# Node table loops: TensorE transposes the next block ahead of the last block's table, and ScalarE takes a batch's square root at the end of its step

**Profiler page.** How to read it: one execution, slowest core, us unless ns; L and a number is a source line. 1 busy time by engine, 2 the same in 40 slices (tenths; PEclk the granted TensorE clock), 3 DMA queues, 4 the chain that set the end, 5 groups by cost and what they waited for, 6 DMA issues and landing times.

```text
span 3582.9 us, 52138 instructions
## 1 busy us (share of the span) xinstructions
PE 2602.3 (73%) x15364; PEld 1990.6 (56%) x15364; DVE 2071.3 (58%) x4219; ACT 1555.5 (43%) x3919; POOL 2362.9 (66%) x2449
## 2 busy tenths in 40 slices
PE   3388898864444468888778888567877775877776
PEld 2377676443443345666546666346666664666665
DVE  4365555632223247777557777437767774777776
ACT  2376665420000035444264444236666633666662
POOL 0777777057777727777657777267777737777773
PEclk9998778865555569999879999659889996888997
DMA  4543343132122222222132222166666617666660
GB/s 97 82 88 80 82 83 69 76 107 53 52 52 52 52 60 62 63 62 62 50 84 62 62 62 57 40 186 185 181 184 179 184 44 206 181 182 182 177 178 28
DMA packets 351654, 360.72 MB, mean 101 GB/s; under 512 B 125198, under 2 KB 274389, under 8 KB 351381
## 3 DMA queue, kind: packets, MB, share of 16 engines
q0 software_dynamic: 89600, 211.77, 22.4%
q1 hardware_dynamic: 255638, 143.69, 15.2%
q10 hardware_dynamic: 6148, 1.93, 0.3%
HBM read 327.08 MB, written 30.26 MB: 100 GB/s over the span
## 4 chain that ended last, share of the span: by engine, by line
POOL 35%; PE 34%; issue 14%; DVE 8%; DMA 5%; ACT 2%; SPq 1%; ACTq 1%; DVEq 0%; POOLq 0%
POOL gathered_rows L532 22%; PE QX L1366 19%; POOL gathered_rows L549 13%; PE NU L1366 9%; PE MTB L1366 4%; DMA gathered_rows<-key_value_rows,src_index 2%; DVE gathered_rows L834 1%; DMA query_window<-gat_target_scores 1%; DVE sums_transposed L834 1%; PE MID L1366 1%; DVE messages L834 1%; ACTq L601 1%; DMA gathered_rows<-gcn_rows 1%; SPq L436 0%; DMA open_tiles<-end_ahead_penalty 0%
## 5 line engine op out<-in xcount | busy, mean ns | idle before, releaser
L532 POOL DMA_INDIRECT gathered_rows<-key_value_rows,src_index x832 | 816.4, 981 | 310.5 <-issue 251.9
L549 POOL DMA_INDIRECT gathered_rows<-gcn_rows,src_index x720 | 683.5, 949 | 311.9 <-issue 215.5
L834 DVE TENSOR_TENSOR sums_transposed<-sums_transposed,NU 128x512 f32 x624 | 425.5, 682 | 717.8 <-PE NU L1366 716.6
L1366 PE MATMUL NU<-gathered_rows 128*128 128x128 f32 x2496 | 492.4, 336 | 347.8 <-DMA gathered_rows<-relation_rows,src_relation_index 275.6
L1366 PEld LDWEIGHTS NU<-gathered_rows 128*128 128x128 f32 x2496 | 450.3, 241 | 399.7 <-issue 332.7
L532 POOL DMA_INDIRECT gathered_rows<-gat_rows,src_index x416 | 404.5, 972 | 209.4 <-issue 123.8
L549 POOL DMA_INDIRECT gathered_rows<-relation_rows,src_relation_index x416 | 398.5, 958 | 148.1 <-issue 126.5
L1366 PE MATMUL NU<-edge_node_onehot,messages 128*128 128x128 f32 x2496 | 455.3, 313 | 13.2 <-DVE messages L834 12.5
L794 ACT ACTIVATE gathered_rows<-iota_window,dst_in_window_by_edge 128x128 f32<-128x128 f32 x832 | 264.8, 389 | 440.3 <-PE NU L1366 436.6
L1366 PEld LDWEIGHTS NU<-edge_node_onehot,messages 128*128 128x128 f32 x2496 | 409.7, 223 | 28.4 <-issue 19.7
L1366 PE MATMUL MTB<-edge_node_onehot,edge_factors 128*8 128x128 f32 (+1 forms) x2496 | 417.2, 294 | 6.0 <-DVE extra_sums_transposed L834 5.6
(11 more groups left out here) (294 smaller groups left out, 4151.0 us busy)
## 6 DMA issues: line engine op xcount, KB each, us to landing
query_window<-query_rows SPq DMA_DIRECT2D x832, 66.0 KB
dst_in_window_row<-dst_in_window SPq DMA_DIRECT2D x156, 256.0 KB
gathered_rows<-key_value_rows,src_index POOLq DMA_INDIRECT x832
relation_rows<-gathered_rows SPq DMA_DIRECT2D x25, 512.0 KB, 2.6
gathered_rows<-gcn_rows,src_index POOLq DMA_INDIRECT x720, 2.5
dst_in_window_row<-src_place_and_block SPq DMA_DIRECT2D x28, 256.0 KB, 4.8
gathered_rows<-gat_rows,src_index POOLq DMA_INDIRECT x416
query_window<-gat_target_scores SPq DMA_DIRECT2D x416, 2.0 KB
```

The costliest lines, as they stand in the source:

```text
L532: pool.indirect_dma_start(out=rows_of(a, s)[:, t, :], out_offset=None, in_=a["table"], in_offset=bass.IndirectOffsetOnAxis(ap=srcI[:, TPG ...
L549: pool.indirect_dma_start(out=linear_rows(p["k"], k)[:, t, :], out_offset=None, in_=p["table"], in_offset=bass.IndirectOffsetOnAxis(ap=p[" ...
L834: return dve.tensor_tensor(o, x, y, op)
L1366: return pe.matmul(o, l, r, start=start, stop=stop)
```

**Old kernel.**

| what | value |
|---|---|
| median of three runs | 3592.62 us (3584.68 to 3599.36) |
| the profiled execution, its own time | 3584.9 us |
| span of its trace | 3582.9 us |
| TensorE matmuls busy | 2602.3 us (73% of the span) |
| VectorE busy | 2071.3 us (58%) |
| ScalarE busy | 1555.5 us (43%) |
| POOL busy | 2362.9 us (66%) |
| mean granted clock of TensorE | 0.813 of full speed |

**Computes.**

```python
h = jnp.maximum(_layernorm(x, axis=-1), 0.0)
x = x + _L0_gnn_ref(h, ...)   # graph attention, one head
h = jnp.maximum(_layernorm(x, axis=-1), 0.0)
x = x + _L1_gnn_ref(h, ...)   # relational layer: eight weights, one for each kind of edge
h = jnp.maximum(_layernorm(x, axis=-1), 0.0)
x = x + _L2_gnn_ref(h, ...)   # two graph convolutions
h = jnp.maximum(_layernorm(x, axis=-1), 0.0)
x = x + _L3_gnn_ref(h, ...)   # two layers of attention with four heads
```

**Change tried.** Two pairs of statements in `norm_tables` trade places, one on ScalarE and one on TensorE. VectorE, SP and POOL have the same instructions in the same order as before, and no engine has more or fewer instructions of its own.

```diff
             def norm_tables(m, n):
                 for i in range(STEPS):
-                    for j in range(NBT):
-                        if BATCH[j][1] == i + 1:
-                            deviations(m, j)
                     if i - 1 in AT and n in (2, 4):
                         turned(AT[i - 1], m)
                     if i in AT:
                         normed(AT[i], m)
                     if i - 2 in AT and n in (0, 1, 2):
                         stage_table(AT[i - 2], n)
+                    for j in range(NBT):
+                        if BATCH[j][1] == i + 1:
+                            deviations(m, j)
...
                     if f is not None and i < NBK:
                         finish_block(i, f)
+                    if i in AT:
+                        turn(AT[i], m)
                     if i - 1 in AT:
                         table_block(AT[i - 1], m, n)
-                    if i in AT:
-                        turn(AT[i], m)
```

**Outcome.** The edit saved 1.5% of the run time.

The changed kernel takes **3538.7 us** (median of 4 runs, 3523.8 to 3545.7), the kernel before 3588.7 beside it (median of 4). The ratio is 0.985, with a 95% interval of 0.983 to 0.987: 1.5% faster, 50 us. The prediction was 3553. The profiled execution took 3523.8 us (span 3522.0), the shortest of the four, so the two profiles differ by 61 us and not by 50.

What follows compares the result with a forecast made beforehand. The loops were taken as bound by waits, not work, with every loop's end on the path. Terms 11.5 + 11 + 6.5 + 10.5 = 39.5 us took the median from 3592.6 to 3553 us, range 3530 to 3580.

Steps and rivals of the forecast that it cites:

- nothing moves: All loops: a length that does not depend on the loops bounds what follows; time 3593 us, chance 0.05.
- the exchange is given back: TensorE: the transposition, now in front, waits for its relu as long as the copy cost; only holes pay, 3571 us; chance 0.12.
- The rule of the Trainium skill: Whole kernel: gains generally come from making the most-contended engine faster; by it the sum is 0, the time 3592.6 us.
- First loop, 11.5: First loop: VectorE's copy under the previous table, 0.94 us a block, hole kept at 0.87; 11.5 us less, bounds 7, 16.
- Second loop, 11: Second loop: TensorE full at 2.04 us a block, hole kept at 0.63; 11 us less, bounds 5 and 14.
- Third loop, 6.5: Third loop: exchange costs nothing under a 1.07 us ring, each hole shrinks by 1.3; 6.5 us less, bounds 4 and 10.
- Fourth loop, 10.5: Fourth loop, granted clock 0.56: block from 1.79 to 1.44 us, holes 3 us less; 10.5 us taken, bounds 5 and 14.
- The clock: Second loop's table at half speed would lose the 11 us; fourth loop at full speed gains more; both within the range.
- The rival that would have made it slower: Third and fourth loops: table comes 0.76 us later behind the transposition; 38 us lost, 3631 us at worst; chance 0.03.

Runs made afterwards that it cites:

- exchange in two loops: The changed kernel with TensorE's exchange taken back in the third and fourth loops, the square root moved in all four: 3537.0 us, 0.986 of the kernel before.

**Why the prediction was right, and where its sizes were off.**

**The mechanism held in the main.** Waits on rings of instructions bounded the loops, both parts cut them, and POOL's gathers came earlier by what the loops gave. Against "nothing moves" and "the exchange is given back" stand the last columns of the table, though in the second loop the exchange is indeed given back as long as the square root is not moved. The rule of the Trainium skill that the prediction cites from the page "Perfetto Trace Analysis" (its sentence stands at the head of the section "Identifying Performance Opportunities") did not decide here: no engine got less work and 50 us went.

**The sum was 39.5 and the loops gave 54.9.** Three of the four loops went beyond their own bounds (14.6 against 14, 10.8 against 10, 15.6 against 14), and all four errors point the same way. That the time, 3538.7, still fell into the range owes something to luck: it lies at the end of the worked bounds (3539), which had been widened to 3530 for the spread of the runs, and the medians gained 50 us, less than the loops. By terms:

- *First loop, 11.5: measured 14.0.* The ring was 1.75 for two blocks where I had 1.87: the copy is followed by the relu after 0.17 (58.28 to 58.45), where I had taken the 0.27 of the old order, and it starts 0.78 after the table (57.50 to 58.28), where I had 0.84; the transposition takes a little more than its 0.21. The hole that is left is 1.60 − 0.87 = 0.73, not 0.87. Five blocks take 5.02, predicted 5.57.
- *Second loop, 11: measured 14.6.* TensorE is full, as said, but at 1.94 a block and not 2.04. The 1.82 that I took for the table was the time to the next start in the old order; in the new one it is 1.72. The stores did not get in the way, at 0.47 of the DMA engines over the window. Five blocks take 10.3, predicted 10.8. This step had a wrong mechanism behind a nearly right number: the prediction priced the exchange at 11 and kept the hole at 0.63, as if the square root's place did not matter, but alone the exchange gives 2.4, and the hole grows to 4.46 − 1.94 = 2.52.
- *Third loop, 6.5: measured 10.8 and 9.2.* That the exchange costs nothing held in size, though not quite in kind: the gap at a batch's end is 2.09 without it and 2.33 with it, at the same level. The hole that stays was worked at 1.3 and is 1.25. I then took more than the worked 0.8 for each; the row says 0.84. The rest is the start of the loop, where the first five gaps are together 5 us shorter, and the clock, 0.75 to 0.93 over the loop itself.
- *Fourth loop, 10.5: measured 15.6.* This is the step that failed most plainly. I held the clock at its 0.56 and took TensorE's block there at 1.44. At the lower level it is 1.28 (the table's 1.02 was again the time to a late start, 0.85 now), and above all the level did not stay: with the exchange TensorE runs through at the lower level, the clock rose after three blocks, and a block takes 1.08. "The clock" stood among the rivals as something that the loop might happen to have; that the change itself sets it was not seen.

**The rival that would have made it slower**, the table held up behind the transposition, exists as the 0.24 us a hole of the third loop, about 1 us in all.

**What stays open.** The profiled executions differ by 6 us beyond the loops, 4.5 of them behind the last turn of blocks, in code that is unchanged; the changed kernel's other runs, at 3538 to 3546, don't show so much. Why the time from a table to the next start was 0.10 to 0.17 longer when a transposition of the new block followed it was not tried. And the runs show that more matmul work a block, or the exchange, brings the higher level in this loop; they do not show what exactly decides, since at 2.4 GHz stops as long do no harm and the kernel before got the level back once with them.

**What to carry to other kernels.**

Find which ring of waits sets the time of one block and which chain sets the hole between batches, and price a change of order for each loop with both in view: here two parts worth 13 and 20 us alone were worth 52 together, because without the one the other gives much of its gain back at the batch ends, and because the fourth loop's granted clock, 0.68 with the exchange and 0.50 with the square root alone, is 0.88 with both. A window with a low granted clock and an engine that looks busy is a lead, not a constant: look for short stops that repeat in every block, and try to fill or remove them before working out a time at the lower level. And for a price in a new order, take durations that are not themselves the distance to a late start.

**What the runs showed of the hardware.**

- More matmul work made a loop shorter. Two overwritten transpositions a block took the fourth loop from 43.1 to 33.9 us, and in the kernel before from 49.7 to 43.5, with the granted clock going from 0.57 to 0.93 and from 0.56 to 0.85.
- High busy time of TensorE did not bring the higher level. With the square root alone moved, the fourth loop had no hole behind its first two batches, PE was busy 40.72 of 49 us, and the granted clock was 0.50:

```profile
2277.00:2326.00 49.00, 40.72 (x96) 22.87 (x97) 24.77 (x103) 19.29 (x58) 2.77 (x1) 0.50 0.17 60
```

  With the exchange as well, it was busy 24.75 of 37 us at 0.87:

```profile
2250.00:2287.00 37.00, 24.75 (x97) 14.17 (x97) 24.47 (x104) 18.30 (x57) 2.77 (x1) 0.87 0.23 79
```

  The busy time hides stops of 0.35 us: a transposition's row lasts 0.42 us where the next instruction can start 0.21 after it. The distances between starts show the stops.
- Stops of one length go with either level. Stops of 0.35 us in blocks of 1.79 went with a granted clock of 0.50 (exchange in two loops, 2268 to 2280), and stops of 0.36 in blocks of 1.07 with 1.00 (changed kernel, 2270 to 2274). In both loops the last fall to 1.2 GHz came within 2 us behind a wait at an early batch's end, of 1.68 and 2.06 us.
